# One compare for a block of one-hots, and the root product moved into the convolution's block

## The edit

In `one_hots` the 50 `tensor_scalar` compares of a block (128 x 128 each, the lane of an edge as a scalar of each partition) become one `tensor_tensor` compare of 128 x 6400, with the iota repeated over the tiles and the lane repeated along each tile; the lanes are kept in bf16. `root_product` is no block of its own any more: `conv_window` loads R first, TensorE makes the root product ahead of its loop in batches of five columns through two banks, ScalarE copies the turned columns and takes the products to `mem.h` (VectorE took them before), all while GpSimd starts its gathers.

```diff
--- before.py
+++ after.py
@@ -736,7 +736,7 @@
 def one_hots(nc, ctx, mem):
 
     room = Room(mem.scratch)
-    lane = room(2 * TC).rearrange("p (a t) -> p a t", a=2)
+    lane = room(2 * TC, BF16).rearrange("p (a t) -> p a t", a=2)
     w = room(2 * TC * 3, BF16).rearrange("p (a t f) -> p a t f", a=2, f=3)
     w_parts = room(TT * 3, BF16).rearrange("p (t f) -> p t f", f=3)
     rest = room(TT)
@@ -858,11 +858,10 @@
                     dve.sem_inc(s["dve_passed"], 1)
                     v.tensor_scalar(to_edge[:, slot, :], lanes[:, slot, :], mem.lane[:, 0:1], None,
                                     ALU.is_equal, saturate=False).then_inc(s["made_edge"], 1)
-                    for t in range(TC):
-                        last = v.tensor_scalar(to_node[:, slot, t * P:(t + 1) * P], mem.iota_b[:, :],
-                                               lane[:, slot, t:t + 1], None, ALU.is_equal,
-                                               saturate=False)
-                    last.then_inc(s["made_node"], 1)
+                    v.tensor_tensor(to_node[:, slot, :].rearrange("p (t e) -> p t e", e=P),
+                                    mem.iota_b[:, :].unsqueeze(1).to_broadcast([P, TC, P]),
+                                    bcast(lane[:, slot, :], P), ALU.is_equal,
+                                    saturate=False).then_inc(s["made_node"], 1)
 
                 def take(slot, b):
                     dve.wait_ge(s["summed"], b + 1)
@@ -1366,68 +1365,12 @@
                     assert n[0] == STEPS
 
 
-def root_product(nc, ctx, mem, phase, root, unsorted):
...
```

More of the change, by code:

```diff
@@ L1426, with conv_window @@
 CONV = ("weights_loaded basis0 basis1 index_ready pool_passed iota_ready factors_ready hot used summed kept "
-        "weighed added dve_passed took_branch turned")
-def conv_window(nc, mem, s, table, weights):
+        "weighed added dve_passed took_branch turned root_loaded root_turned root_copied root_done root_taken")
+def conv_window(nc, mem, s, table, weights, root):
     room = Room(mem.arena[:, 0:14600])
@@ L1445, in conv_window @@
     acc = mem.acc[0:C, :]
+    PER = 5
+    batches = [range(m, min(m + PER, M)) for m in range(0, M, PER)]
+    turned = room(2 * PER * NP)[0:C, :].rearrange("p (a n) -> p a n", a=2)
+    root_weights = room(C)[0:C, :]
     iota = mem.ps[:, 5, 0:W]
@@ L1469, in _ @@
             size = KS * KS * C
+            sp.dma_start(root_weights, root).then_inc(s["root_loaded"], 16)
             for i2 in range(KS):
@@ L1481, in _, with root_product @@
         def _(pe):
-            pe.sem_inc(s["summed"], 2)
+            def root_product(n):
+                pe.wait_ge(s["root_copied"], n + 1)
+                if n >= 2:
+                    pe.wait_ge(s["root_taken"], n - 1)
+                for at, m in enumerate(batches[n]):
+                    last = nc.tensor.matmul(mem.ps[0:NP, n % 2, at * C:(at + 1) * C],
+                                            turned[:, n % 2, at * NP:(at + 1) * NP], root_weights,
+                                            start=True, stop=True)
+                last.then_inc(s["root_done"], 1)
+            pe.sem_inc(s["summed"], 2)
+            pe.wait_ge(s["root_loaded"], 16)
+            for n, batch in enumerate(batches):
+                if n >= 2:
+                    pe.wait_ge(s["root_copied"], n - 1)
+                for at, m in enumerate(batch):
+                    last = nc.tensor.matmul(mem.ps[0:C, 2 + n % 2, at * NP:(at + 1) * NP],
+                                            mem.y[:, m * C:(m + 1) * C], mem.ident[0:NP, 0:NP],
+                                            start=True, stop=True)
+                last.then_inc(s["root_turned"], 1)
+                if n:
+                    root_product(n - 1)
+            root_product(len(batches) - 1)
+            pe.wait_ge(s["root_taken"], len(batches))
             pe.wait_ge(s["weights_loaded"], 16 * KS)
@@ L1525, in _, with root_copy, root_take @@
                 show(0, slot, slot)
+            def root_copy(n):
+                cols = len(batches[n]) * NP
+                act.wait_ge(s["root_turned"], n + 1)
+                if n >= 2:
+                    act.wait_ge(s["root_done"], n - 1)
+                nc.scalar.activation(turned[:, n % 2, 0:cols], mem.ps[0:C, 2 + n % 2, 0:cols],
+                                     ACT.Copy).then_inc(s["root_copied"], 1)
+            def root_take(n):
+                first, cols = batches[n][0] * C, len(batches[n]) * C
+                act.wait_ge(s["root_done"], n + 1)
+                nc.scalar.activation(mem.h[:, first:first + cols], mem.ps[0:NP, n % 2, 0:cols],
+                                     ACT.Copy).then_inc(s["root_taken"], 1)
+            for n in range(len(batches)):
+                root_copy(n)
+                if n:
+                    root_take(n - 1)
+            root_take(len(batches) - 1)
             with act.Fori(0, PAIRS_OF_GROUPS - 1) as i:
@@ L1597, in conv @@
     spline_table(nc, ctx, mem, f"z{n}", weights, root, unsorted)
-    root_product(nc, ctx, mem, f"root{n}", root, unsorted)
     with semaphores(nc, f"conv{n}", " ".join(sorted(set((PROPAGATE + " " + CONV).split())))) as s:
@@ L1602, in conv @@
         with nc.If(unsorted == 0):
-            conv_window(nc, mem, s, mem.table, weights)
+            conv_window(nc, mem, s, mem.table, weights, root)
             to_node_major(nc, mem, s, False)
```

## The computation

```python
def _L0_gnn_ref(emb, edge_weight, row, col, num_layers):
    w = edge_weight[:, None]
    X = emb
    for _ in range(num_layers):
        msgs = w * X[col]
        X = jax.ops.segment_sum(msgs, row, num_segments=n)
    return X

def _sconv(x, src, dst, basis, wi, W, R, b):
    n = x.shape[0]
    z = jnp.einsum('nc,kco->nko', x, W)
    msg = jnp.zeros((src.shape[0], W.shape[2]), x.dtype)
    for s in range(basis.shape[1]):
        msg = msg + basis[:, s, None] * z[src, wi[:, s]]
    agg = jax.ops.segment_sum(msg, dst, num_segments=n)
    cnt = jax.ops.segment_sum(jnp.ones((dst.shape[0],), x.dtype), dst, num_segments=n)
    agg = agg / jnp.clip(cnt, 1.0)[:, None]
    return agg + x @ R + b
```

## Where the time went without the edit

| what | value |
|---|---|
| median of three executions | 11378.32 us |
| the profiled execution, its span | 11373.97 us, 11372.2 us |
| VectorE, TensorE, GpSimd, ScalarE busy | 50%, 57%, 62%, 21% of the span |
| slices 9 and 10 of 40 (284.3 us each; the one-hots): VectorE, DMA, GB/s | 9 and 9 tenths, 6 and 6 tenths, 235 and 238 |
| gathers of the convolutions (L1462), 4848 of them | 4573.9 us busy, 943 ns each; 1460.2 us between them end in "issue" |
| load of a block's lanes (1600 KB), store by destination, store by source (800 KB each), us to landing | 8.8, 7.2, 3.9 |

### One profiled run, no edit

One profiled execution on the slowest core, in us unless ns is written; L12 is line 12 of the kernel. 1 busy time (PEld: TensorE's weight loads), 2 busy tenths in 40 slices (PEclk: granted clock), 3 DMA queues, 4 the chain that ended last, 5 costly groups with the idle time before them and its releaser, 6 DMA issues. The chain is left out here.

```text
span 11372.2 us, 224877 instructions
## 1 busy us (share of the span) xinstructions
PE 6503.2 (57%) x78380; PEld 5291.9 (47%) x78380; DVE 5670.3 (50%) x12235; ACT 2429.6 (21%) x5199; POOL 7053.4 (62%) x7464
## 2 busy tenths in 40 slices
PE   3444444301588956666665666666656666666677
PEld 1222222201588944544454454544544454455677
DVE  5444444499766734444443444444434444443666
ACT  1111111100355611111111111111111111111444
POOL 5777777600255547777774777777737777776344
PEclk7566655655799978888887888888868888888888
DMA  1000000066676711111110111111101111111565
GB/s 45 9 9 10 9 9 10 27 235 238 227 236 232 258 28 21 21 21 21 21 21 15 22 21 21 21 21 21 21 15 21 21 21 21 21 21 18 182 211 199
DMA packets 476238, 745.40 MB, mean 66 GB/s; under 512 B 217956, under 2 KB 392341, under 8 KB 468758
## 3 DMA queue, kind: packets, MB, share of 16 engines
q1 hardware_dynamic: 269290, 660.96, 17.6%
q0 software_dynamic: 206848, 83.15, 5.6%
HBM read 628.95 MB, written 114.66 MB: 65 GB/s over the span
## 5 line engine op out<-in xcount | busy, mean ns | idle before, releaser
L1462 POOL DMA_INDIRECT arena<-node_table,index_slots x4848 | 4573.9, 943 | 1927.3 <-issue 1460.2
L1492 PE MATMUL ps<-arena 128*128 128x256 f32 x9696 | 2934.0, 469 | 1896.8 <-DVE arena L1552 1895.1
L1492 PEld LDWEIGHTS ps<-arena 128*128 128x128 f32 x9696 | 2277.3, 241 | 2483.9 <-issue 2042.4
L534 POOL DMA_INDIRECT records_by_block<-arena x1616 | 1547.3, 957 | 663.0 <-issue 595.6
L921 POOL TENSOR_TENSOR arena<-arena 128x416 f32<-128x416 f32 x980 | 926.4, 945 | 1639.2 <-ACT arena L1017 1638.7
L1545 DVE TENSOR_TENSOR arena<-arena,ps 128x2048 f32<-128x2048 f32 x606 | 1386.6, 2288 | 66.8
L1540 DVE TENSOR_TENSOR arena<-dst_in_window,ps 128x128 f32<-128x128 f32 x606 | 174.5, 288 | 2470.1 <-PE ps L1492 2470.1
L1515 ACT ACTIVATE arena<-ps 128x512 f32<-128x512 f32 x606 | 626.8, 1034 | 2883.4 <-PE ps L1492 2883.4
L980 PE MATMUL ps<-x_parts,arena 128*128 128x32 bf16 x36015 | 1051.5, 176 | 209.5 <-DVE x_parts L1067 179.6
L1499 PE MATMUL ps<-arena 128*32 128x96 f32 x9696 | 855.3, 247 | 496.6 <-ACT arena L1517 496.6
L980 PEld LDWEIGHTS ps<-x_parts,arena 128*128 128x128 fp8e4 x36015 | 987.5, 95 | 234.2 <-issue 231.1
(11 more groups left out here) (215 smaller groups left out, 5419.9 us busy)
## 6 DMA issues: line engine op xcount, KB each, us to landing
arena<-onehot_of_dst SPq DMA_DIRECT2D x245, 800.0 KB, 6.4
arena<-onehot_of_src SPq DMA_DIRECT2D x245, 800.0 KB, 4.4
arena<-dst_lane_rows SPq DMA_DIRECT2D x49, 1600.0 KB, 8.8
arena<-node_table,index_slots POOLq DMA_INDIRECT x4848, 2.4
arena<-basis_factors SPq DMA_DIRECT2D x606, 80.0 KB, 2.0
onehot_of_dst<-arena SPq DMA_DIRECT2D x49, 800.0 KB, 7.2
onehot_of_src<-arena SPq DMA_DIRECT2D x49, 800.0 KB, 3.9
records_by_block<-arena POOLq DMA_INDIRECT x1616, 2.1
```

What stands on the lines that cost most here:

```text
L534: nc.gpsimd.indirect_dma_start(mem.records, bass.IndirectOffsetOnAxis(q.place[:, slot, j:j + 1], 0), q.slot[:, slot, j, :], None).then_inc ...
L1462: nc.gpsimd.indirect_dma_start(stage[:, slot, j, :], None, table, bass.IndirectOffsetOnAxis(mem.index[:, slot, j:j + 1], 0)).then_inc(s[f" ...
L1492: last = nc.tensor.matmul(out, left[:, slot, j, :, :].rearrange("p k c -> p (k c)"), right[:, slot, j, :, :].rearrange("p w k -> p (w k)") ...
```

## Expected

It took VectorE to pace the one-hots and the gathers to wait behind the root product in the convolutions. 146 + 69 = 215 us off 11378 gave 11163 us, rounded to 11162 us, range 11118 to 11215 us.

## Measured

The edit saved 1.8% of the run time.

The kernel after took 11170.15 us, the median of four executions (11164.55 to 11172.68), against 11378.58 us for the kernel before in the same comparison. The ratio is 0.9817 with a 95% interval of 0.98 to 0.9834: 208 us faster. Its profiled execution has a span of 11166.5 us, 205.7 us less than before.

The account below looks back on a forecast made before the run.

Parts of the forecast that it names:

- 146 us from the one-hots: One-hots stage, paced by VectorE: each block gets 3.0 us shorter, 49 blocks 146 us.
- 69 us from the three convolutions: Each convolution gains 49 us at its start and gives back 26 us, so 23 us, three of them 69 us.
- The compare's duration: One-hots on VectorE: one tensor_tensor of 6400 elements takes 6.9 us, at 1.06 ns for one more element, replacing 9.88 us.
- The rival: One-hots: 8-bit output slows the compare to 11.8 us, 1.9 us over the fifty; 11402 us in all; chance of slower 0.06.
- The DMA: One-hots: same bytes in about 10.8 us a block instead of 13.8 us, 8 tenths busy, just keeping up.
- What was won at the start of a convolution: Convolution start: the root product's 49.0 us ahead of the convolution's own start all goes, three times.
- What was given back: Convolution start: after three groups, 24 gathers, the gathers stand still about 57 - 31 = 26 us behind the root product.
- the chain back to GpSimd adds some 7 us: Convolution start: from the root product's end back to GpSimd's next gather, some 7 us within the 57 us.
- The terms ahead of it: Convolution start: root product about 48 us of work plus one or two; 24 gathers run ahead, 30 us (31 in the subtraction).
- The sum of the convolutions: Three convolutions, each gaining 49 - 26 = 23 us, 69 us together.

## Review

### Why the prediction was right, and where its terms were off

The prediction was 11162 us, a gain of 215 us; measured were 11170 us and 208 us. It had two terms, 146 us from the one-hots and 69 us from the three convolutions. In the traces the first measured 150 us and the second 51 us, and 5 us more lay behind the last convolution, where the code is unchanged. So the convolutions missed by 18 us, and the total by only 7 to 9 us, because the other two differences happened to go the other way: that much of its closeness is luck.

**The main cause.** About 150 of the 208 us come from the one-hots, where VectorE sets the pace: fifty compares of 128 columns cost 9.88 us a block, one tensor_tensor of 6400 columns costs 6.82 us, and that 49 times. With this part of the change alone the kernel took 11218.86 instead of 11369.4 us, 151 us less. What makes it faster is the number of instructions, not their form: the same tensor_tensor cut into fifty took 10.19 us a block, more than the fifty tensor_scalar before, and the kernel 11323.35 us; cut into twenty-five it took 8.46 us and the kernel 11244.58 us. From these two, an instruction of this form costs 69 ns on top of 1.05 ns a column. The tensor_scalar streams a column in 3.55 us / 6400 = 0.55 ns, half of that, yet fifty small ones spent 198 ns each, of which only 71 ns are columns. The change gave up the quicker stream to pay the fixed cost once.

The Trainium skill, "Vector Engine (DVE) Microarchitecture Reference", section "Measured stream behaviour on trn2", states 1.0417 ns a column and about 75 ns an instruction for built-in one- and two-source operations, measured on streams of 32-bit integers. The runs agree for the tensor_tensor (1.05 and 69 ns), though its elements are bf16 and fp8 here, and not for the small tensor_scalar with its scalar in SBUF (about 127 ns fixed, and 0.55 ns a column); there the measurement decides.

**The compare's duration.** The prediction put a line through two fp32 rows (2048 elements in 2.292 us, 1616 in 1.835 us) and reached 6.9 us; measured were 6.82 us, and 49 x (9.88 - 6.82) = 150 us instead of 146 us. That a repeated operand costs nothing, and that an 8-bit output does not either, was right. The rival, that the narrow output would bring 1.84 ns a column as in a row of before (4.502 us for 2450 bf16 elements), did not come: that instruction writes every third element, here the output is dense. Whether the stride is what made it slow was not tried. The Trainium skill, "VectorE: DVE Perf Modes", section "What auto-detection actually checks", gives a tensor_tensor its double rate only if every tensor is 16-bit with step 1 or -1. The 6.82 us for 6400 elements agree: the output is 8-bit and the lane has step 0, and the rate is that of the fp32 rows.

**The DMA.** The prediction said that it would just keep up, 8 tenths busy. It did, at a share of 0.88. It had read 6 tenths of the slices of before; the share over the stage was 0.68.

**What was won at the start of a convolution.** The prediction counted 49.0 us for the product's own block. From the load of R to the first gather the time fell by 48.9 us in the first convolution (50.1 to 1.2 us) and by 50.0 and 48.8 us in the others. Right.

**What was given back.** The prediction had the gathers run three groups ahead and then stand still for 26 us behind the root product. The place, the chain and the 24 gathers were right. The pause was 30.02 us, less the 0.30 us that lie between any two gathers, so 29.7 us. The term that was mis-sized is "the chain back to GpSimd adds some 7 us": from ScalarE's last copy of the product to the next gather it took 3952.21 - 3940.35 = 11.9 us, of which TensorE's first window product alone is 6.67 us. The terms ahead of it were right: the root product was taken 49.1 us after the load of R (predicted 49 to 50), and the 24 gathers were through after 31.2 us (predicted 31). The prediction gave no row for its 7 us. The trace of before had the first product already, at 6.14 us and a mean granted clock of 0.59:

```profile
4103.45 6.14 PE L1492 MATMUL ps<-arena 128*128 128x256 f32 x16 [15.31 <-DVE arena L1552]
```

A window on it (columns as in the last section):

```profile
4103.50:4109.50 6.00, 6.00 (x16) 4.62 (x16) 0.00 (x0) 0.15 (x1) 4.71 (x5) 0.59 0.14 27
```

The same 16 matmuls took 3.72 us two groups later. Window products of the kernel after, TensorE only:

```profile
3940.68 6.67 PE L1463 MATMUL ps<-arena 128*128 128x256 f32 x16 [0.65 <-ACT nodes L1509]
3951.45 6.41 PE L1463 MATMUL ps<-arena 128*128 128x256 f32 x16 [4.10 <-DVE arena L1543]
...
3962.45 3.72 PE L1463 MATMUL ps<-arena 128*128 128x256 f32 x16
```

The granted clock tells why: 0.50, the 1.2 GHz level, all through the root product, 0.55 and 0.57 on average in the first two window products, and 1.00, the 2.4 GHz level, in the one of 3.72 us. Length times clock is the same for all three: 3.7, 3.7 and 3.7 us.

That this pause is what the convolutions give back is shown. With only six of the root product's thirteen batches made, the three pauses fell to 4.3, 5.7 and 5.6 us, 74 us less together, and the convolutions took 75 us less together. With the left side of group 1 made ahead of the right side of group 2 at the start, the fourth group's gathers went without a pause, the pauses behind them were 22.5, 22.8 and 23.6 us, 21 us less together, and the kernel took 11139.73 us, 229 us less than before instead of 208.

**The sum of the convolutions.** Predicted 3 x 23 = 69 us, measured 51 us between the traces of before and after, 57 us between the two kernels that each have one part, and 62 us in time with the root product alone. The traces settle where these 51 us come from. The starts won 147.7 us (48.9, 50.0 and 48.8 us), the pauses (30.02, 29.62 and 30.26 us, each less 0.30 us) took 89.0 us back, which leaves 58.7 us. The gathers themselves took 4581.2 us in the trace of after against 4573.9 us before, 7.3 us more, which leaves 51.4 us; measured were 51.2 us. These 7.3 us are not shown to come from the change. Gathers of the convolutions (count, busy us, mean ns) in the kernel after, with the root product alone, with the left side of group 1 first, and with the compare cut into twenty-five:

```profile
L1409 POOL DMA_INDIRECT arena<-node_table,index_slots x4848 | 4581.2, 945 | 1867.7 <-issue 1444.5 <-DVE index_slots L1564 230.9 <-DVE index_slots L1547 192.3
L1410 POOL DMA_INDIRECT arena<-node_table,index_slots x4848 | 4574.1, 944 | 1866.3 <-issue 1446.0 <-DVE index_slots L1565 230.5 <-DVE index_slots L1548 189.8
L1409 POOL DMA_INDIRECT arena<-node_table,index_slots x4848 | 4574.1, 944 | 1842.5 <-issue 1427.7 <-DVE index_slots L1564 229.5 <-DVE index_slots L1547 185.3
L1411 POOL DMA_INDIRECT arena<-node_table,index_slots x4848 | 4584.8, 946 | 1863.2 <-issue 1425.8 <-DVE index_slots L1566 230.7 <-DVE index_slots L1549 206.6
```

The third of these kernels has the whole change and the short gathers. In the first and the last, GpSimd's other indirect DMAs, which no kernel here changes, were longer too: 1549.5 and 1552.1 us in sum against 1547.3 us before and 1547.0 and 1547.6 us in the other two. What sets this pace is open. The root product's gain without it is the 57 us between the two kernels that each have one part, whose gathers took 4574.3 and 4574.1 us.

### What to carry to other kernels

Where an engine is busy end to end with many small instructions, compare the time of one with what its columns cost: the rest is paid for each, and one long instruction in a slower form can win. When work is moved beneath another engine's stream, find the first instruction behind it that the stream waits for. What the stream can run ahead of it is all that is hidden; the order of two independent instructions at the start can add to it, as here, where one swap took 21 us out of the three pauses. And price the first product at the clock that its engine then has. When two traces are compared by stages, first compare the length of an instruction that is the same in both: here 2 ns more for each of 4848 gathers made 7 to 11 us.

### What the runs showed of the hardware

The small tensor_scalar compare (128 bf16 columns, scalar in SBUF) held VectorE for 198 ns and the tensor_tensor of the same 128 columns for 204 ns, though they stream at 0.55 and 1.05 ns a column. So their fixed parts differ, about 127 and 69 ns. The first figure rests on one size and on the large instruction's rate; whether the scalar, the quicker mode or something else makes it larger was not tried.

TensorE's granted clock stayed at 0.50 (1.2 GHz) through 43 us of small fp32 matmuls (32 rows by 98, 98 rows by 32) although the profile shows the engine as 98% busy there, and reached 1.00 (2.4 GHz) only behind them, in the products with 128 rows. Windows of the kernel after: the root product, then the first, the second and the third window product. Columns: start:end, length, busy us (count) of TensorE, its weight loads, VectorE, ScalarE and GpSimd, granted clock, DMA share, GB/s.

```profile
3897.00:3940.00 43.00, 42.07 (x236) 38.18 (x236) 7.52 (x7) 11.08 (x26) 19.10 (x21) 0.50 0.08 13
3940.70:3947.30 6.60, 6.60 (x16) 5.00 (x16) 0.00 (x0) 0.00 (x0) 0.00 (x0) 0.55 0.05 12
3951.50:3957.80 6.30, 6.30 (x16) 4.83 (x16) 0.00 (x0) 0.17 (x1) 4.37 (x5) 0.57 0.13 23
3962.50:3966.10 3.60, 3.60 (x16) 2.90 (x16) 0.00 (x0) 0.15 (x1) 2.29 (x3) 1.00 0.14 33
```

Two window products back to back took 8.70 us, with a pause between them 6.67 and 6.41 us. The first window product took 6.67, 5.93 and 6.34 us in the three convolutions. At the rate of the one of 3.72 us each pause would be 2.2 to 3.0 us shorter; this is an estimate, as no run here had the clock up at that point.
